# A decoder layer on one core: attention in half precision, tokens sorted by expert, feed-forward last

## The chip, the cores and the metric

The program runs on one core of a Trainium2 chip. The metric is device time in microseconds, from launch to the last output, the median of the runs of one kernel. A profiled execution has a span of its own, from the first to the last instruction, which is a little shorter than its time.

## The reference

x has 4 sequences of 256 tokens of 256 features. The layer adds three branches one after the other, each on a layer norm (LN) of the current x:

```
x = x + attn(LN(x))      # causal convolution of 3 taps to q, k, v of 64 each; q, k, v through
                         # wq, wk, wv to 8 heads of 64; softmax in blocks of 16 tokens; wo; proj_w
x = x + experts(LN(x))   # expert e = min(token_id // 3125, 3); W = ctx_2048[e], 256 x 256, for all
                         # three: y = (silu(x W^T) * (x W^T)) W^T for the tokens of that expert only
x = x + ffn(LN(x))       # 1024 wide; W_up, W_gate, W_down rounded to {-1, 0, 1} x mean(|W|);
                         # y = (silu(x Wu^T) * (x Wg^T)) Wd^T
```

Token numbers are drawn from 13 to 99985, so some 3% each fall to experts 0 to 2 and the rest to expert 3. Both kernels are written for any numbers.

## The kernel before

The five engines run programs written out by hand, and semaphores join them. A table (`uses`, made into a plan by `plan_banks`) says which of the eight banks of TensorE's result memory each product fills, in what order, and who must have read the bank before it is filled again. The 1024 tokens are two halves of 512, each 4 tiles of 128.

Values that need more than half precision are split into an f16 high part and an f16 remainder (`_hi`, `_lo`; "remainder" below), and a product of two such values is three f16 products. ScalarE writes high parts as it copies a bank out, VectorE remainders.

Attention, per half: LN (`stats_of`, `moments`, the inverse root, `normalise`), transposes (`transposes`), convolutions to k and v and to q (`conv`, 18 products of 512 columns each, L1135), a product for each of the 8 heads that turns q into t (`t_product`, L1155, f32), its copies to `t_hi` (ScalarE, L522) and `t_lo` (VectorE, L858), `scores` in blocks of 16 tokens (L1170 to L1172), softmax, `mixed_values` (L1190), `heads_out` (L1200) and `project` (L1209). Scales that keep numbers in f16's range come from maxima of the weights, in chains of one-column VectorE steps; `t_scale` is one. The inverse root is Newton's iteration, on VectorE or in 12 steps on Pool (`inverse_root`, L403 to L406).

Experts: there is no sorting. All 512 tokens of a half go through all 4 experts, each time multiplied by a mask of 0 and 1 (`mask_high`, `mask_low`, the latter mostly on Pool, L453). A half and an expert are two chunks of 128 hidden values. One chunk k is

```
for w, m in ((ctxT_hi, hm_hi[h]), (ctxT_lo, hm_hi[h]), (ctxT_hi, hm_lo[h])):   # up(k), L1330:
    for j in range(2):                                                         # 6 of 512 columns
        last = mm(o[:, :], w[:, j, e, P * r:P * r + P], m[:, e, j, :], ...)
```

then silu on ScalarE (L651), the product with the bank on VectorE (L1047), high part (L640) and remainder (L992), and `down(k)` with 12 products of 256 columns (L1363). There are 16 such chunks, and then 16 of the feed-forward: 8 products of 512 columns for up and gate (L1343) and 8 of 256 for down (L1363). `down` trails `up` by `LAG = 3` chunks. `add_down` (L1000) adds a half's result to `x_sb`, LN follows, and the output leaves by plain transfers from SyncE's and ScalarE's queues.

## Time and profile before

| | us |
|---|---|
| runs of the kernel | 189.84, 198.33, 198.3; median 198.3 |
| profiled execution: its time | 192.15 |
| profiled execution: its span | 190.4 |
| TensorE busy / VectorE busy | 169.6 / 147.3 |
| ScalarE busy / Pool busy | 92.3 / 74.7 |

The profile's page calls the engines PE (TensorE; PEld is its weight loading), DVE (VectorE), ACT (ScalarE), POOL (GpSimd) and SP (SyncE). The page's ends of matmuls are modelled: the duration printed for one is its way through the engine, and what one costs in a row of them is the distance from start to start. The granted clock is a share of TensorE's full speed, 2.4 GHz; the other level is 1.2 GHz.

### The profile page before, as it was taken

The numbers are of one execution on the slowest core, as the hardware profiler recorded it, in microseconds if no ns is written. First come the engines' busy times: TensorE is split into PE (matmuls) and PEld (weight loads), VectorE is DVE, ScalarE is ACT, GpSimd is POOL, SyncE is SP. The second block draws the span as 40 slices with busy tenths as digits, with TensorE's granted clock in tenths as the row PEclk, the third lists the DMA queues.
The fourth block names the chain that finished last, engine by engine and source line by source line (L and its number), as shares of the span: only waits on it lengthen the run. The fifth ranks groups of instructions, "written<-read, shape, count | busy, mean of one in ns | idle before, by whom it ended". The sixth has DMA issues, their size and how long they took to land. (4 is left out here: it accounts for less than half of the span.)

```text
span 190.4 us, 3270 instructions
## 1 busy us (share of the span) xinstructions
PE 169.6 (89%) x1184; PEld 110.0 (58%) x1184; DVE 147.3 (77%) x317; ACT 92.3 (48%) x149; POOL 74.7 (39%) x99
## 2 busy tenths in 40 slices
PE   3989885479999799999998996999899999999990
PEld 3946441125464489869745763666566566566670
DVE  4997459954899978787999799999673988577553
ACT  3279953202951637259645472444455346444530
POOL 7503127999999910000398349404200051000000
PEclk9999996978999759999999999999999999999999
DMA  5999892000000000000000000000000000004003
GB/s 175 308 346 348 245 255 50 0 0 2 0 3 0 3 0 3 0 2 3 2 0 0 0 3 0 0 3 0 0 2 0 3 0 2 3 0 110 0 0 110
DMA packets 11205, 9.45 MB, mean 50 GB/s; under 512 B 3571, under 2 KB 10739, under 8 KB 11190
## 3 DMA queue, kind: packets, MB, share of 16 engines
q1 hardware_dynamic: 10738, 8.72, 16.4%
q10 hardware_dynamic: 452, 0.53, 0.9%
q8 instruction: 9, 0.15, 0.3%
q14 instruction: 6, 0.05, 0.1%
HBM read 8.20 MB, written 1.05 MB: 49 GB/s over the span
## 5 line engine op out<-in xcount | busy, mean ns | idle before, releaser
L651 ACT ACTIVATE t_hi_st<-bank,sc 128x512 f32<-128x512 f32 x32 | 22.0, 688 | 39.8 <-PE bank L1343 20.7
L1047 DVE SCALAR_TENSOR_TENSOR v_bd<-bank,sc,t_hi_st 128x512 f32<-128x512 f32 x32 | 23.9, 747 | 13.5 <-PE bank L1343 13.0
L1363 PE MATMUL bank<-ctxT_hi,v_bd 128*128 128x256 f16 x128 | 23.6, 273 | 0.0
L992 DVE TENSOR_TENSOR v_bd<-v_bd 128x512 f16<-128x512 f32 x32 | 23.0, 719 | 0.1
L640 ACT ACTIVATE v_bd<-v_bd 128x512 f16<-128x512 f32 x32 | 19.9, 623 | 4.0 <-DVE v_bd L1047 4.0
L1135 PE MATMUL bank<-xT_st,mask 128*128 128x512 f16 (+1 forms) x72 | 18.7, 402 | 2.7 <-issue 2.6
L522 ACT ACTIVATE t_hi_st<-bank,sc 65x512 f16<-65x512 f32 x16 | 10.4, 681 | 18.0 <-DVE sc L913 10.3
L1155 PE MATMUL bank<-q_sb,A_sb 128*65 128x512 f32 x32 | 18.7, 681 | 0.3 <-DVE t_lo_st L858 0.3
L453 POOL TENSOR_TENSOR t_lo_st<-t_hi_st,mask 128x512 f16<-128x512 f16 x6 | 8.1, 1380 | 26.2 <-DVE t_hi_st L973 26.2
L403 POOL TENSOR_TENSOR root<-root 128x4 f32<-128x4 f32 x12 | 3.1, 256 | 38.3 <-DVE root L699 37.7
L1363 PE MATMUL bank<-ctxT_lo,v_bd 128*128 128x256 f16 x64 | 17.4, 272 | 0.0
L1343 PE MATMUL bank<-t_hi_st,upT 128*128 128x512 f16 x64 | 16.4, 379 | 0.0
L1343 PE MATMUL bank<-t_hi_st,gateT 128*128 128x512 f16 x64 | 16.4, 379 | 0.0
L1363 PE MATMUL bank<-downT,v_bd 128*128 128x256 f16 x128 | 16.1, 273 | 0.0
L1135 PEld LDWEIGHTS bank<-xT_st,mask 128*128 128x128 f16 (+1 forms) x72 | 7.2, 108 | 13.9 <-issue 7.9
L1363 PEld LDWEIGHTS bank<-downT,v_bd 128*128 128x128 f16 x128 | 12.5, 98 | 4.2
L1363 PEld LDWEIGHTS bank<-ctxT_hi,v_bd 128*128 128x128 f16 x128 | 12.5, 98 | 3.6 <-issue 0.5
L858 DVE SCALAR_TENSOR_TENSOR t_lo_st<-bank,sc,t_hi_st 65x512 f16<-65x512 f32 x16 | 11.2, 735 | 1.2 <-ACT t_hi_st L522 1.1
L453 POOL TENSOR_TENSOR gate_nat<-t_hi_st,mask 128x512 f16<-128x512 f16 x6 | 9.0, 1530 | 5.3 <-DVE t_hi_st L973 5.3
L1343 PEld LDWEIGHTS bank<-t_hi_st,gateT 128*128 128x128 f16 x64 | 6.3, 98 | 7.6
L1190 PEld LDWEIGHTS bank<-pT_sb,v_bd 128*128 128x128 f32 x64 | 9.3, 228 | 1.6 <-ACT pT_sb L531 1.1
L417 POOL TENSOR_TENSOR v_bd<-v_tok,blkmask 128x256 f32<-128x256 f32 x16 | 10.1, 676 | 0.0
(205 smaller groups left out, 356.1 us busy)
## 6 DMA issues: line engine op xcount, KB each, us to landing
v_bd<-in_x_dram SPq DMA_DIRECT2D x2, 512.0 KB, 5.5
up_nat<-in_w_up_dram SPq DMA_DIRECT2D x1, 1024.0 KB, 7.2
gate_nat<-in_w_gate_dram SPq DMA_DIRECT2D x1, 1024.0 KB, 9.5
down_nat<-in_w_down_dram SPq DMA_DIRECT2D x1, 1024.0 KB, 10.9
ctx_nat<-in_ctx_dram SPq DMA_DIRECT2D x1, 1024.0 KB, 6.9
x_sb<-in_x_dram SPq DMA_DIRECT2D x8, 128.0 KB, 3.7
out_dram<-x_sb SPq DMA_DIRECT2D x6, 128.0 KB, 2.4
convw_sb<-in_conv_w_dram SPq DMA_DIRECT2D x1, 576.0 KB, 5.4
```

The costliest lines, as they stand in the source:

```text
L417: nc.gpsimd.tensor_tensor(v_bd[:, TILES * h + i, :, b, :], v, m[:, :, b, :], ALU.mult).then_inc(vbd_ready, 1)
L453: nc.gpsimd.tensor_tensor(hm_lo[h][:, e, c, :], hT_lo[:, c, half], mask[:, e, half], ALU.mult).then_inc(mlo_ready, 1)
L522: nc.scalar.activation(t_hi[:, NB * h:NB * (h + 1), i, :], src, ACT.Copy, scale=col["t_scale"][0:W1]).then_inc(thi_ready, 1)
L640: nc.scalar.activation(hid_hi[:, k % HID, :], hid[:, k % HID, :], ACT.Copy).then_inc(hidhi_ready, 1)
L651: nc.scalar.activation(silu_sb[:, k % 2, :], src[:, :], ACT.Silu, scale=col["silu_x" if k < NX else "silu_f"]).then_inc(silu_ready, 1)
L858: nc.vector.scalar_tensor_tensor(t_lo[:, NB * h:NB * (h + 1), i, :], src, col["t_scale"][0:W1], t_hi[:, NB * h:NB * (h + 1), i, :], ALU.mu ...
L992: nc.vector.tensor_tensor(hid_lo[:, k % HID, :], hid[:, k % HID, :], hid_hi[:, k % HID, :], ALU.subtract).then_inc(hidlo_ready, 1)
L1047: nc.vector.scalar_tensor_tensor(hid[:, k % HID, :], src[:, :], col["hid_x" if k < NX else "hid_f"], silu_sb[:, k % 2, :], ALU.mult, ALU.m ...
L1135: last = mm(o[0:m, :].rearrange("p (n s) -> p n s", n=2), w[:, tap, c, cols], xs[:, c, 2 * h:2 * h + 2, tap:tap + S], start=(i == 0), stop ...
L1155: end(("t", h, i), mm(o[0:W1, :], A_sb[:, i, :], q_sb[:, NT * h:NT * (h + 1)], start=True, stop=True))
L1343: last = mm(o[:, :], w[:, j, P * c:P * c + P], m[:, j, NT * h:NT * (h + 1)], start=(n == 0), stop=(n == 3))
L1363: last = mm(o, lhs[:, k % HID, P * i:P * i + P], rhs, start=(c == 0 and m == 0 and i % 2 == 0), stop=(c == CHUNKS - 1 and m == len(pairs) ...
```

## The change

It is a rewrite of most of the kernel; these are its parts.

- Convolutions: the remainder of q's weights is stacked beside their high part, so that q needs 12 products of 128 rows where it needed 18 (`conv_q`). Biases are folded into the weights, scales come from sums of squares instead of maxima.
- `t_product`: two f16 products for one of f32; operands are stacked as 64 + 64 rows.
- `mixed_values`: the block mask is laid into the values once; 16 products of 32 rows each, on four row groups of TensorE's array.
- `heads_out`: tokens leave in rows, split in f16; `sort_heads` multiplies them by a 0/1 order (`order`), which sorts the half by expert; `project` in f16.
- Sorting: Pool compares the token numbers (`members`), TensorE counts places (`count_places`), VectorE writes the order (`ordering`). Pool finds each tile's first expert and the tiles in which an expert begins (`first_experts`, `pair_tables`). VectorE packs these 7 numbers of a half into one word (`table_code`), which TensorE and VectorE load into registers (`expert_numbers`, `edge_numbers`).
- x itself is gathered in sorted order by four indirect transfers per half, issued by Pool and added to the projection's bias (`gather_rows`); the result is scattered by eight (`scatter_rows`).
- Experts: a half is 7 passes (`PAIRS`): 4 tiles with their first expert, and 3 for experts 1 to 3, each in the tile where it begins. Two passes make a step of 512 columns. Rows that don't belong to the expert of a pass get a factor of 0 when the result is added (`add_expert`).
- The inverse root is one power on Pool (`root`).
- The order of work on every engine is written out: both halves of the experts are interleaved with the LN of the other half, and in the feed-forward, which stands last, input products (`ff_in`) run ahead over the eight banks and the two column halves of `ff_down` go separately.

```diff
-LAG = 3
+PAIRS = (((0, 0), (0, 1)), ((0, 2), (0, 3)), ((1, 1), (1, 2)), ((1, 3),))
+PER_HALF = 7
...
-                for n in range(3):
-                    step(nc.gpsimd.tensor_tensor(a, y, y, ALU.mult))
-                    step(nc.gpsimd.tensor_tensor(a, a, v, ALU.mult))
-                    step(nc.gpsimd.tensor_scalar(a, a, -0.5, 1.5, ALU.mult, ALU.add))
-                    step(nc.gpsimd.tensor_tensor(y if n < 2 else rstd[:, tiles], y, a, ALU.mult))
+                tell(root_ready, nc.gpsimd.tensor_tensor(rstd[:, tiles], var[:, tiles], minus_half[:, :], ALU.pow))
...
+            def gather_rows(h):
+
+                pool.wait_ge(dma["projb"], 16)
+                pool.wait_ge(rows_ready, h + 1)
+                for i in range(TILES * h, TILES * (h + 1)):
+                    pool.indirect_dma_start(out=x_sb[:, i, :], out_offset=None, in_=xrows,
+                                            in_offset=bass.IndirectOffsetOnAxis(ap=rows_i[:, i:i + 1], axis=0),
+                                            compute_op=ALU.add).then_inc(dma["rows"], 16)
+
+            def scatter_rows(h, i):
+
+                pool.wait_ge(down_used, 2 * PER_HALF + TILES * h + i + 1)
+                T = TILES * h + i
+                pool.indirect_dma_start(out=outrows, in_=x_sb[:, T, :], in_offset=None,
+                                        out_offset=bass.IndirectOffsetOnAxis(ap=rows_i[:, T:T + 1], axis=0)
+                                        ).then_inc(stored, 16)
...
             def t_product(h, i):
...
-                end(("t", h, i), mm(o[0:W1, :], A_sb[:, i, :], q_sb[:, NT * h:NT * (h + 1)], start=True, stop=True))
+                mm(o[0:W1, :], A_one[:, i, :], q_one[:, h], start=True, stop=False)
+                end(("t", h, i), mm(o[0:W1, :], A_two[:, i, :], q_two[:, h], start=False, stop=True))
...
+            def mixed_values(h):
                 pe.wait_ge(pT_ready, h + 1)
...
+                for i in range(TILES):
+                    for c in range(4):
+                        rows = slice(32 * c, 32 * c + 32)
+                        last = mm(o[c][:, P * i:P * i + P], v_par[h][rows, i, :, :].rearrange("p b w -> p (b w)"),
+                                  pT_sb[rows, i, :], start=True, stop=True, tile_position=(32 * c, 0))
...
+            def moe_up(k):
...
+                for m, (w, xs) in enumerate(((ctxT_hi, x_hi), (ctxT_lo, x_hi), (ctxT_hi, x_lo))):
...
+                    for j, (edge, t) in enumerate(PAIRS[g]):
+                        for r in range(2):
+                            for c in range(2):
+                                f = slice(P * r, P * r + P)
+                                if edge:
+                                    lhs, rhs = w[:, c, t, f], xs[:, c, bass.ds(edge_tile[h][t - 1], 1), :]
+                                else:
+                                    lhs, rhs = w[:, c, bass.ds(expert[h][t], 1), f], xs[:, c, t, :]
+                                last = mm(o[:, P * (2 * j + r):P * (2 * j + r) + P], lhs, rhs,
+                                          start=(m == j == r == c == 0), stop=(m == 2 and c == 1), skip_group_check=True)
...
+            def moe_down(k):
...
+                for j, (edge, t) in enumerate(PAIRS[g]):
                     n = 0
+                    for lhs, w in ((hid_hi, ctxT_hi), (hid_hi, ctxT_lo), (hid_lo, ctxT_hi)):
+                        for c in range(2):
+                            rhs = w[:, c, t, :] if edge else w[:, c, bass.ds(expert[h][t], 1), :]
+                            last = mm(o[:, D * j:D * j + D], lhs[:, k % HID, P * (2 * j + c):P * (2 * j + c) + P], rhs,
                                       start=(n == 0), stop=(n == 5))
```

How the instructions stand on the engines. First TensorE in the expert stage, before: one chunk's first part of 6 products of 512 columns, and the start of its second part (`v_bd` holds the hidden values, `t_lo_st` the masked input).

```order
L1330 MATMUL bank<-t_lo_st,ctxT_hi 128x512 x2
L1330 MATMUL bank<-t_lo_st,ctxT_lo 128x512 x2
L1330 MATMUL bank<-t_lo_st,ctxT_hi 128x512 x2
L1363 MATMUL bank<-ctxT_hi,v_bd 128x256
L1363 MATMUL bank<-ctxT_lo,v_bd 128x256
L1363 MATMUL bank<-ctxT_hi,v_bd 128x256 x2
```

The same place now, in the step of the second half's first two tiles (`ctx_nat` holds the input, `work` the hidden values): products of 128 columns, and ahead of each that picks its expert by a register one or more instructions that are no matmul.

```order
L1854 REGISTER_ALU
L1854 ISA
L1854 MATMUL bank<-ctx_nat,ctxT_hi 128x128
L1854 ISA
L1854 MATMUL bank<-ctx_nat,ctxT_hi 128x128
L1854 ISA
L1854 MATMUL bank<-ctx_nat,ctxT_hi 128x128
L1854 ISA
L1854 MATMUL bank<-ctx_nat,ctxT_hi 128x128
L1854 REGISTER_ALU x2
```

512 columns in one instruction became four of 128, with register work between them. Second, TensorE ahead of the first t product of half 0, before.

```order
L1135 MATMUL bank<-xT_st,mask 64x512 x18
L1084 MATMUL bank<-ident,ln_sb 128x128 x8
L1259 MATMUL bank<-ident,maxes 3x128
L1145 MATMUL bank<-ident,vT_sb 128x64 x4
L1263 MATMUL bank<-wsum,ones 128x3
L1155 MATMUL bank<-q_sb,A_sb 65x512
L1269 MATMUL bank<-mdiag,ones 128x3
```

The same place now, with what is waited for (L1668 is q's convolution, L1929 a scale, L1946 loads the expert words, L1598 is the transposition of half 1).

```order
L1668 MATMUL bank<-xT_st,conv_st 128x512 [waits wlo_ready,G_ready]
L1668 MATMUL bank<-xT_st,conv_st 128x512 x11
L1929 MATMUL bank<-mrow,ones 128x1 [waits row_max,yb_ready]
L1946 TENSOR_LOAD code [waits chosen_ready]
L1946 ISA x4
L1598 MATMUL bank<-ident,ln_sb 128x128 [waits rows_ready,ln_done,A_ready,A_hi_ready]
```

The load of the expert words, which waits for Pool's and VectorE's tables, moved in between the convolutions and everything that follows on TensorE. Third, Pool in the middle of the attention, before: it adds the projection's bias to x, which a plain transfer has brought, and masks values and hidden values.

```order
L442 TENSOR_TENSOR x_sb<-x_sb,projb_sb 128x1024 [waits loaded_x,loaded_projb]
L442 TENSOR_TENSOR x_sb<-x_sb,projb_sb 128x1024
L417 TENSOR_TENSOR v_bd<-v_tok,blkmask 128x4x64 [waits vtok_ready]
L417 TENSOR_TENSOR v_bd<-v_tok,blkmask 128x4x64 x7
L453 TENSOR_TENSOR t_lo_st<-t_hi_st,mask 128x512 [waits hlo_ready,mask_ready]
```

Pool at the same place now, the gather of half 0 to that of half 1.

```order
L631 DMA x_sb<-in_x_dram,rows_i 128x256 [waits rows_ready,loaded_projb,pool_scalar]
L631 DMA x_sb<-in_x_dram,rows_i 128x256 x3
L533 TENSOR_TENSOR rstd<-var,minus_half 128x4 [waits ln_seed]
L618 TENSOR_SCALAR sc<-means 128x1 [waits recips_ready,root_ready]
L619 TENSOR_SCALAR sc<-recips 128x1 [waits pool_scalar]
L620 TENSOR_SCALAR sc<-means 128x1 [waits pool_scalar]
L621 TENSOR_SCALAR sc<-sc,means 128x1 [waits pool_scalar]
L631 DMA x_sb<-in_x_dram,rows_i 128x256 [waits rows_ready,loaded_projb,pool_scalar]
```

The gather of half 1 stands behind half 0's second root, where before SyncE's queue loaded x in 8 plain transfers at the start.

## Rows read from the trace of the kernel before

**Rows 1.** Windows: length, busy PE, PEld, DVE, ACT, POOL, granted clock, DMA share, GB/s.

```profile
0.00:12.70 12.70, 8.59 (x58) 7.76 (x59) 9.83 (x40) 4.72 (x7) 6.15 (x17) 1.00 0.92 267
...
24.60:52.70 28.10, 21.41 (x76) 9.11 (x75) 20.26 (x55) 10.48 (x18) 24.14 (x13) 0.88 0.18 43
52.70:76.40 23.70, 22.35 (x297) 16.28 (x297) 21.46 (x25) 11.64 (x18) 14.59 (x10) 0.86 0.01 2
76.40:93.60 17.20, 16.84 (x127) 14.52 (x124) 13.93 (x39) 11.24 (x17) 0.06 (x1) 1.00 0.01 1
93.60:139.30 45.70, 42.54 (x275) 26.87 (x273) 42.08 (x79) 21.54 (x36) 24.19 (x36) 1.00 0.00 1
139.30:185.40 46.10, 46.10 (x299) 29.06 (x297) 30.68 (x60) 20.91 (x35) 3.19 (x12) 1.00 0.05 12
185.40:190.40 5.00, 0.44 (x4) 0.14 (x2) 1.66 (x4) 0.00 (x0) 0.00 (x0) 1.00 0.37 105
```

**Rows 2.** The chain that ended last, in order of time: start, duration, what.

```profile
136.70 1.29 PE bank L1330 x6
137.99 1.31 PE bank L1363 x12
139.30 1.73 PE bank L1343 x8
```

**Rows 3.** TensorE in order of time: start, duration, line, tiles, count.

```profile
55.35 1.05 PE L1155 MATMUL bank<-q_sb,A_sb 128*65 128x512 f32 x2
56.24 0.17 PE L1170 MATMUL bank<-k_hi,t_hi_st 65*128 65x16 f16 x1
...
73.11 1.06 PE L1225 MATMUL bank<-ident,tern 128*128 128x128 f16 x16
74.00 0.17 PE L1170 MATMUL bank<-k_hi,t_hi_st 65*128 65x16 f16 x1
```

**Rows 4.** TensorE in order of time, heads and mixed values.

```profile
76.42 3.70 PE L1200 MATMUL bank<-xT_st,G_sb 128*128 128x256 f32 x16
...
86.63 2.00 PE L1190 MATMUL bank<-pT_sb,v_bd 128*128 128x128 f32 x16
88.47 1.04 PE L1233 MATMUL bank<-ident,ctx_nat 128*128 128x128 f32 x8
```

**Rows 5.** Groups of instructions: busy us, mean ns, idle time before and its releaser.

```profile
L1047 DVE SCALAR_TENSOR_TENSOR v_bd<-bank,sc,t_hi_st 128x512 f32<-128x512 f32 x32 | 23.9, 747 | 13.5 <-PE bank L1343 13.0 <-ACT t_hi_st L651 0.3
...
L992 DVE TENSOR_TENSOR v_bd<-v_bd 128x512 f16<-128x512 f32 x32 | 23.0, 719 | 0.1
...
L858 DVE SCALAR_TENSOR_TENSOR t_lo_st<-bank,sc,t_hi_st 65x512 f16<-65x512 f32 x16 | 11.2, 735 | 1.2 <-ACT t_hi_st L522 1.1
...
L522 ACT ACTIVATE t_hi_st<-bank,sc 65x512 f16<-65x512 f32 x16 | 10.4, 681 | 18.0 <-DVE sc L913 10.3 <-PE bank L1155 7.6
...
L1000 DVE SCALAR_TENSOR_TENSOR x_sb<-bank,sc,x_sb 128x256 f32<-128x256 f32 x16 | 6.6, 476 | 0.9 <-PE bank L1363 0.9
...
L643 ACT ACT_TABLE_LOAD x1 | 1.3, 1283 | 0.0
```

**Rows 6.** VectorE, then Pool, in order of time around a layer norm.

```profile
128.21 1.40 DVE L681 BATCH_NORM_STATS2 stats<-x_sb 128x6 f32<-128x256 f32 x4
...
134.82 1.38 DVE L740 TENSOR_SCALAR ln_sb<-x_sb,mv,rstd 128x256 f32<-128x256 f32 x4 [1.77 <-POOL rstd L406]
...
130.58 0.20 POOL L403 TENSOR_TENSOR root<-root 128x4 f32<-128x4 f32 x1 [9.39 <-DVE root L699]
```

**Rows 7.** VectorE, then Pool, in order of time, where both are at work.

```profile
31.95 3.71 DVE L851 SCALAR_TENSOR_TENSOR k_lo<-k_sb,sc,k_hi 64x512 f16<-64x512 f32 x1
...
31.41 5.44 POOL L424 TENSOR_SCALAR tern<-up_nat,sc 128x2048 f16<-128x2048 f32 x1 [1.29 <-DVE sc L840]
...
102.13 0.57 POOL L403 TENSOR_TENSOR root<-root 128x4 f32<-128x4 f32 x1 [0.51 <-DVE root L699]
```

**Rows 8.** Transfers by tile: KB each, median us from issue to landing.

```profile
out_dram<-x_sb SPq DMA_DIRECT2D x6, 128.0 KB, 2.4
```

More of the change, by code:

```diff
@@ L1044, in _, with product @@
+            def product(k):
+                moe = STEP[k][0] == "moe"
+                n = width(k)
+                src = filled(dve, ("mup" if moe else "gate", k))
                 dve.wait_ge(silu_ready, k + 1)
@@ new lines, in _ @@
+            hid_low(2)
+            product(3)
+            normalise(2, 1, range(0, 4))
+            hid_low(3)
+            add_expert(0)
+            add_expert(1)
+            ln_low(2, 1, 0)
+            ln_low(2, 1, 1)
+            add_expert(2)
+            add_expert(3)
+            product(4)
+            stats_of(3, 0, range(0, 4))
+            hid_low(4)
+            moments(3, 0)
+            product(5)
+            normalise(3, 0, range(0, 4))
+            hid_low(5)
+            product(6)
@@ new lines, in _ @@
+            ln_low(3, 0, 0)
+            ln_low(3, 0, 1)
+            product(7)
+            hid_low(6)
+            hid_low(7)
+            add_expert(4)
+            add_expert(5)
+            product(8)
+            hid_low(8)
+            product(9)
+            product(10)
+            add_expert(6)
+            hid_low(9)
+            hid_low(10)
+            add_expert(7)
+            product(11)
+            stats_of(3, 1, range(0, 4))
+            moments(3, 1)
+            hid_low(11)
@@ new lines, in row_numbers @@
+            def row_numbers(h):
+                o = begin(("rows", h))
+                pe.wait_ge(order_ready, TILES * (h + 1))
+                pe.wait_ge(row_of_ready, 1)
+                for c in range(TILES):
+                    for i in range(TILES):
+                        last = mm(o[:, c:c + 1], order[h][:, i, P * c:P * c + P],
+                                  row_of[:, TILES * h + i:TILES * h + i + 1], start=(i == 0), stop=(i == TILES - 1))
+                end(("rows", h), last)
```

2320 lines of the change are left out of this document (1429 added, 891 removed), and 11 rows, old and new, of the table uses.

## The prediction, made before the change was run

> **What bounds the kernel now.** I read the busy time by stage first [rows 1], then the chain of work that ended last in order of time [rows 2]. TensorE is busy for 169.6 of 190.4 us and nearly alone on the chain. The expert stage (93.6 to 139.3) and the feed-forward (139.3 to 185.4) are as long as their matmuls: a chunk of the expert stage is 6 products of 512 columns and 12 of 256, 1.29 + 1.31 = 2.60 us, and a chunk of the feed-forward is 8 products of 512 and 8 of 256, 1.73 + 8/12 x 1.31 = 2.60 us [rows 2]. Sixteen of each are 41.6 us. VectorE is busy for 42.1 us of the expert stage's 45.7, so it is close behind there, and for 30.7 of 46.1 in the feed-forward [rows 1]. Between 24.6 and 52.7 TensorE has 6.7 us of gaps and VectorE 7.8: ScalarE's copies of the t products stand idle 10.3 us for a scale that VectorE works out and 7.6 us for TensorE [rows 5]. The granted clock was 0.88 and 0.86 of full in the two stretches from 24.6 to 76.4, which mix the 1.2 and 2.4 GHz levels, and 1.00 from 76.4 on [rows 1].
>
> **The expert stage.** Before, every token goes through all four experts. Now each half of 512 sorted tokens has 4 tiles with one expert each and 3 more passes for tiles in which experts meet: 7 passes of 128 tokens instead of 16 (4 experts by 4 tiles). A pass is 12 products of 128 columns and 6 of 256. Sixteen f16 products of 128 columns took 74.00 - 73.11 = 0.89 us, 0.056 each, weight load and all [rows 3], so the first part costs 12 x 0.056 = 0.67. The six of 256 cost 1.31 / 2 = 0.65 [rows 2]. Fourteen passes are 18.5 us against 41.6: TensorE loses 23.1 us of work. The stage then no longer hangs on TensorE. On VectorE, between the first product and the last LN remainder ahead of the feed-forward, I count 7 products (0.66, start to start), 6 remainders (0.60), one attention add (1.28), two LN statistics, their moments and normalisations (2 x 3.3), 7 expert adds of 0.42 and three LN remainder pairs of 1.28: 4.6 + 3.6 + 1.3 + 6.6 + 2.9 + 3.8 = 22.8 us. To that come the first expert product and ScalarE's turn with its table load of 1.28 ahead of it (2.7 in all) and the turn from a normalisation through TensorE and ScalarE back (2): 27.5. The durations are those of [rows 5, 6], less the 0.08 us by which chained ones overlap. So 45.7 becomes 27.5, and the term is -18.
>
> The selected expert is a register, and 146 register and shape instructions now stand between these matmuls (114 in the first part, 32 in the second). No row has one. The nearest is the score product, 96 of which took 76.42 - 74.00 = 2.42 us with their loads, 0.025 each [rows 3, 4]; 146 of those are 3.7 us, and at four times that 14.6. TensorE has 27.5 - 18.5 = 9 us free in the stage, so 0 to 5 show; I take 1.
>
> **Feed-forward.** The same 16 x 2.60. What is left of the expert stage in front of it (three second parts and one first) is about 3.6 us, where before it was 3 x 1.31, and a transposition of 0.9 stays in it: 46.1 becomes 46. The order lets eight input products run ahead over eight banks. I followed the banks through the table: each is free in time as long as VectorE needs 1.3 us for a chunk in which TensorE needs 2.6, so I cost it at 0.
>
> **Attention.** Sixteen t products in f32 cost 56.24 - 55.35 = 0.89 us [rows 3]; now each is two f16 products of 512 columns, 2 x 0.216 = 0.43 [rows 2]. That takes 7.3 us from TensorE; query convolutions of 12 instead of 18 products per half take 2 x 6 x 0.22 = 2.6. Mixed values stay 16 f32 products per half, of 32 rows instead of 128; eight took 88.47 - 86.63 = 1.84, 0.23 each [rows 4]. I leave them at that price; nothing but a parallel run of row tiles could lower it, by at most 7.4 x 3/4 = 5.5 us. The sort product (8 of 512 columns, 1.7 us) eats what the cheaper projection gives.
> But a half's t products also need 8 copies of 0.68 on ScalarE and 8 remainders of 0.70 on VectorE [rows 5], 5.6 us beside TensorE's 3.5, so they are bound there. Laid out by the new order on each engine: the convolutions start at about 15.5 instead of 12.7, since the weights' scale now comes after ScalarE's norm and seven VectorE steps of 0.2; the first t product at 34, held by the expert words (Pool's chain of some 30 steps of 0.28), by two weight sums on ScalarE and the score weights; the scores of half 0 at 43 instead of 52.7. The scale that cost 10.3 us is gone; what is late next is VectorE. From there to the end of half 1's scores I find 23 us, all VectorE (softmax, 8 remainders, key, context and query remainders, two order tiles, the first rounding pass), as before 23.7. Two more rounding passes (4.4), softmax, adds, statistics and normalisation make the next stage 16 instead of 17.2. So the expert stage starts at 82 instead of 93.6: -11.6. Bounds: 0, if the front gains nothing, to -14.
>
> **LN roots.** On Pool twelve steps took from 130.5 to 134.8 [rows 6]; now one power each. No row has a power; between 0.2 (a step) and 2 us I take 0.5. It is in the stages above.
>
> **Gather and scatter.** x comes through four indirect transfers per half that Pool issues, and the result goes out through eight; before, SyncE's and ScalarE's queues took 2.4 us to landing for one of 128 KB [rows 8]. No row shows an indirect one; Pool's part may be 0.3 to 5 us each. I take 1.2. In the middle the second half's gather starts after half 0's root in Pool's queue, at about 79, and lands at 86; VectorE, behind whose add everything else is queued, asks for it at 89. Hidden, unless one costs over 2. At the end two of the last four are issued beside the last products: the tail grows from 5.0 to 6.5.
> "Who may hold the port" bears on Pool. A VectorE remainder of k took 3.71 us beside a Pool pass of 5.44 [rows 7] where its like of the t products took 0.74 [rows 5]. The Trainium skill (SBUF — State Buffer, section "SBUF: two separate sides") says that VectorE and GpSimd share one port pair under an exclusive lock, and that GpSimd's descriptor writing starves behind VectorE's two-port operations; by that rule the long Pool passes that this change removes help VectorE, and the gather suffers. The row agrees with the first; no run yet shows the second.
>
> **Sum.** 82 + 27.5 + 46 + 6.5 = 162, plus 1 for registers. More waiting on TensorE than before may cost clock: the two stretches at 0.87 hold 43.8 us of its work, and such a clock over the 18.5 us of the expert stage and the transpositions would be about 3, which I add: span 166. The profiled run took 192.15 for a span of 190.4, so 168. The median of the runs is 198.3, two of three being 6 us above the profiled one; I carry 2 of that over: 170.
>
> **Rivals.** (a) Everything at full clock, the row tiles in parallel (-4), registers hidden: 170 - 3 - 1 - 2 - 4 = 160, down to 155. For it: the clock was 1.00 for 110 us [rows 1]. The Trainium skill (TensorEngine Tiling (Array Packing), "Key Properties") says different tiles can load and multiply in parallel; with that the mixed values cost 1.9 instead of 7.4, of which I count 4 on the path. No row tests it. (b) The front gains nothing: Pool's chain of small steps, each with a wait, delays the expert words, and TensorE stands in front of them with the whole first half behind. Such a step took 0.57 at a place where VectorE was busy, against 0.20 [rows 6, 7]; 30 of them 0.4 longer are 12 us: 182, with the registers' 5 up to 187. (c) Indirect transfers are the bound. The tail holds three or four, the gather four in a row. At T us each the cost over my sum is 4 (T - 1.2) at the end and 4 (T - 1.2) - 3 in the middle: T = 4.8 gives 170 + 26 = 196, no change; over 5.7 it is slower than 202. Against it: Pool would have to spend as long on 128 row addresses as on a pass over 2048 columns, 5.44 [rows 7]. (d) The skipping does not pay, since the chain of one chunk (TensorE, ScalarE, VectorE, ScalarE, VectorE, TensorE: some 4 us) is exposed at each of 8 steps: +8, 178. The order keeps two or three steps in flight, against it.
>
> **Chances.** Forecast with (d), 163 to 179: 0.55. (a), 153 to 163: 0.20. (b), 179 to 190: 0.18. (c) 0.07, half of it beyond 202. The range 155 to 187 holds about 0.8. About 2% is what a measurement of this kernel can tell: faster than 194.3 in all but part of (c), 0.93; within 2% 0.03; slower 0.04.
>
> **What would show it.** TensorE's expert matmuls near 18.5 us in a stage of 27; the feed-forward at 2.60 per chunk without gaps; the first t product at 34 and the expert stage at 82; one power in place of twelve steps; the last scatter 6 to 7 us behind the last matmul. Wrong would make it: a clock far under 0.87 in the long middle, a power or an indirect transfer of several us, register steps of 0.1 us and more, or an engine order that I followed wrongly, which is likeliest between 15 and 43 us.

## The result: 169.2 us, and the profile after

| | before | changed | forecast |
|---|---|---|---|
| median, us | 195.3 (4 runs, 189.8 to 198.3) | 169.2 (4 runs, 168.8 to 169.7) | 170, range 155 to 187 |
| ratio | | 0.886, 95% interval 0.875 to 0.897 | |
| profiled span | 190.4 | 167.8 | 166 |

Some executions of every kernel are disturbed and take some per cent longer at a lower granted clock; the ratio (169.2 to 191.1, the middle of 189.8 and 192.3) and all times of the experiments below leave them out, but the profiles of numbers 8, 9, 11 and 12 are of such ones.

The kernel is faster, by about what the sum gave. The parts of the sum were less good than its end, so the span is laid out by stage first; the busy times of before are in [rows 1]. Windows of the changed kernel: stretch, length, busy us (instructions) of PE, PEld, DVE, ACT and POOL, granted clock, DMA share, GB/s.

```profile
7.90:21.20 13.30, 11.67 (x71) 9.26 (x72) 7.65 (x29) 8.64 (x18) 8.29 (x18) 0.50 1.13 320
...
43.10:53.40 10.30, 9.37 (x134) 5.58 (x133) 8.85 (x16) 8.52 (x12) 6.74 (x4) 0.83 0.38 53
...
45.33:48.74 3.41, 3.41 (x17) 1.23 (x14) 2.68 (x4) 2.58 (x2) 2.80 (x3) 0.50 0.51 68
...
53.40:63.20 9.80, 7.83 (x149) 5.76 (x149) 9.70 (x15) 9.80 (x18) 0.00 (x0) 0.96 0.01 3
...
62.70:76.00 13.30, 13.30 (x131) 11.48 (x131) 5.93 (x14) 5.61 (x7) 0.00 (x0) 0.50 0.00 1
...
63.20:85.84 22.64, 22.30 (x245) 19.07 (x245) 11.28 (x32) 12.65 (x19) 3.99 (x7) 0.72 0.01 1
...
99.90:103.20 3.30, 3.30 (x18) 2.85 (x16) 3.30 (x10) 1.00 (x2) 0.00 (x0) 0.51 0.00 0
...
85.84:115.65 29.81, 26.72 (x260) 21.56 (x259) 21.99 (x55) 12.88 (x21) 7.03 (x5) 0.94 0.14 20
115.65:160.68 45.03, 45.03 (x284) 27.32 (x281) 32.57 (x63) 20.85 (x35) 6.20 (x6) 1.00 0.04 13
160.68:167.80 7.12, 0.00 (x1) 0.00 (x0) 0.88 (x2) 0.00 (x0) 2.99 (x4) 0.79 0.21 74
```

| stage | before | forecast | changed |
|---|---|---|---|
| first t product | 24.6 | 34 | 33.9 |
| scores of half 0 begin | 52.7 | 43 | 43.0 |
| scores of half 1 end | 76.4 | 66 | 63.1 |
| expert stage begins | 93.6 | 82 | 85.8 |
| expert stage lasts | 45.7 | 27.5 + 1 (registers) + 3 (clock) | 29.8 |
| feed-forward lasts | 46.1 | 46 | 45.0 |
| from the last matmul | 5.0 | 6.5 | 7.1 |

So 7.8 us came from the start and the attention, 15.9 from the experts and 1.1 from the feed-forward, and 2.1 were given back at the end: 22.7, where the spans differ by 22.6 (the rest is rounding). These shares are read from where the stages begin and end; no run undoes the sorting or the convolutions by themselves.

TensorE of the changed kernel in order of time: start, duration, line, tiles, shape, count, and in brackets the idle time ahead and who ended it. L1687 is the first t product, L1741 the head outputs (half 0, then half 1), L1722 the mixed values (half 0 with `wqT`, half 1 with `wvT`), L1868 a second expert part.

```profile
33.93 0.38 PE L1687 MATMUL bank<-q_one,A_one 128*65 128x512 f16 x1 [0.54 <-DVE q_two L1129]
...
58.61 1.17 PE L1722 MATMUL bank<-pT_sb,wqT 32*128 32x128 f32 x32 [1.16 <-DVE t_lo L1136]
...
64.27 7.09 PE L1741 MATMUL bank<-G_sb,xT_st 64*128 64x64 f32 x64
...
75.25 1.53 PE L1722 MATMUL bank<-pT_sb,wvT 32*128 32x128 f32 x32
...
79.70 3.79 PE L1741 MATMUL bank<-G_sb,xT_st 64*128 64x64 f32 x64
...
98.91 0.38 PE L1868 MATMUL bank<-ctxT_hi,work 128*128 128x256 f16 x2 [2.12 <-DVE work L1246]
```

The 64 records of a half's head outputs took 7.09 us at 1.2 GHz and 3.79 at 2.4. Before, a half's head outputs took 3.70 us at 2.4 [rows 4], so this part gained nothing by its new form. The mixed values of half 1 began at 1.2 GHz and ended at 2.4 (the clock rose at about 76.0); those of half 0 ran at 2.4 throughout. Pool of the changed kernel in order of time: the row of k, a power (it stood as twelve steps in [rows 6]), a gather, two scatters. Behind it VectorE: the word of experts is ready, and the add that needs half 1's gathered rows.

```profile
14.48 3.41 POOL L525 TENSOR_SCALAR k_hi<-ones,sc 1x1024 f16<-1x1024 f32 x1 [3.70 <-DMA ids_sb<-in_ids_dram]
...
80.75 1.05 POOL L533 TENSOR_TENSOR rstd<-var,minus_half 128x4 f32<-128x4 f32 x1 [29.40 <-DVE var L1071]
...
89.51 1.55 POOL L631 DMA_INDIRECT x_sb<-in_x_dram,rows_i  x1 [0.30 <-issue]
...
159.80 0.97 POOL L639 DMA_INDIRECT out_dram<-x_sb,rows_i  x1 [10.33 <-DVE x_sb L1275]
...
163.62 0.96 POOL L639 DMA_INDIRECT out_dram<-x_sb,rows_i  x1 [0.30 <-issue]
```

```profile
28.67 0.16 DVE L1391 CAST code<-code_f 1x2 int32<-1x2 f32 x1
...
94.97 1.40 DVE L1222 SCALAR_TENSOR_TENSOR x_sb<-bank,sc,x_sb 128x512 f32<-128x512 f32 x2
```

### The profile page after: what moved, and what is told of

It is laid out like the page before. It is cut to its first block, busy times and chain, and to the rows that moved or that the text cites. A ratio compares the mean times of both kernels' runs of the same rounds, so it can differ in the third digit from the quotient of the medians.

```text
span 167.8 us, 3785 instructions
## 1 busy us (share of the span) xinstructions
PE 148.3 (88%) x1307; PEld 105.9 (63%) x1307; DVE 114.6 (68%) x289; ACT 92.3 (55%) x157; POOL 50.4 (30%) x98
## 3 DMA queue, kind: packets, MB, share of 16 engines
HBM read 8.60 MB, written 1.05 MB: 57 GB/s over the span
## 4 chain that ended last, share of the span: by engine, by line
PE 65%; DVE 10%; POOL 6%; DMA 5%; issue 4%; ACT 4%; ACTq 3%; DVEq 0%; POOLq 0%
PE bank L1885 16%; PE bank L1902 8%; PE bank L1741 6%; DMA ids_sb<-in_ids_dram 5%; PE bank L1854 5%; PE bank L1868 4%; PE bank L1653 3%; PE bank L1598 2%; POOL out_dram L639 2%; PE bank L1687 2%; POOL k_hi L525 2%; PE bank L1688 2%; PE bank L1668 2%; PE bank L1753 2%; DVE stats L1060 2%
## 5 line engine op out<-in xcount | busy, mean ns | idle before, releaser
L826 ACT ACTIVATE work<-work 128x512 f16<-128x512 f32 (+1 forms) x24 | 14.4, 609 | 19.1 <-DVE work L1240 18.8
L1240 DVE SCALAR_TENSOR_TENSOR work<-bank,sc,w_st 128x512 f32<-128x512 f32 (+1 forms) x24 | 17.2, 726 | 9.3 <-PE bank L1885 3.0
L818 ACT ACTIVATE w_st<-bank,sc 128x512 f32<-128x512 f32 (+1 forms) x24 | 15.8, 665 | 13.2 <-PE bank L1854 7.0
L1246 DVE TENSOR_TENSOR work<-work 128x512 f16<-128x512 f32 (+1 forms) x24 | 15.5, 664 | 3.7 <-ACT work L826 3.5
L1885 PE MATMUL bank<-ctx_nat,upT 128*128 128x512 f16 x64 | 15.6, 379 | 0.0
L1885 PE MATMUL bank<-ctx_nat,gateT 128*128 128x512 f16 x64 | 15.4, 379 | 0.0
L1902 PE MATMUL bank<-downT,work 128*128 128x256 f16 x128 | 15.2, 273 | 0.0
L1902 PEld LDWEIGHTS bank<-downT,work 128*128 128x128 f16 x128 | 12.3, 98 | 3.0 <-DVE work L1246 0.7
L631 POOL DMA_INDIRECT x_sb<-in_x_dram,rows_i x8 | 13.1, 1633 | 2.9 <-issue 1.8
L1868 PE MATMUL bank<-ctxT_hi,work 128*128 (+1 forms) x56 | 10.4, 287 | 2.4 <-DVE work L1246 2.4
L1854 PE MATMUL bank<-ctx_nat,ctxT_hi 128*128 128x128 f16 (+1 forms) x112 | 11.1, 221 | 0.5 <-issue 0.2
L1598 PE MATMUL bank<-ident,ln_sb 128*128 128x128 f32 x48 | 8.4, 328 | 2.9 <-DVE ln_sb L1082 2.4
L1741 PE MATMUL bank<-G_sb,xT_st 64*128 64x64 f32 x128 | 10.9, 346 | 0.0
L1741 PEld LDWEIGHTS bank<-G_sb,xT_st 64*128 64x128 f32 x128 | 10.6, 258 | 0.3 <-issue 0.2
```

What stands on the lines that cost most here:

```text
L631: pool.indirect_dma_start(out=x_sb[:, i, :], out_offset=None, in_=xrows, in_offset=bass.IndirectOffsetOnAxis(ap=rows_i[:, i:i + 1], axis=0 ...
L818: nc.scalar.activation(silu_sb[:, k % 2, 0:n], src[:, 0:n], ACT.Silu, scale=col["silu_x" if moe else "silu_f"]).then_inc(silu_ready, 1)
L826: nc.scalar.activation(hid_hi[:, k % HID, 0:n], hid[:, k % HID, 0:n], ACT.Copy).then_inc(hidhi_ready, 1)
L1240: stt(hid[:, k % HID, 0:n], src[:, 0:n], col["hid_x" if moe else "hid_f"], silu_sb[:, k % 2, 0:n], ALU.mult, ALU.mult).then_inc(hid_ready, 1)
L1246: tt(hid_lo[:, k % HID, 0:n], hid[:, k % HID, 0:n], hid_hi[:, k % HID, 0:n], ALU.subtract).then_inc(hidlo_ready, 1)
L1598: last = nc.tensor.transpose(o[c][:, P * i:P * i + P], ln_sb[:, TILES * h + i, P * c:P * c + P], ident[:, :])
```

## The experiments

All are edits of the changed kernel but the last. Their times are medians and stand against the 169.2 us of the changed kernel, which ran in a job of its own; the kernel before, run beside them, took 190.1 to 190.8 us there. The runs behind one median lie 0.2 to 2.1 us apart, and stages that an edit doesn't touch moved by up to 1.5 us from profile to profile, so a difference under about 1 us says nothing and one of 3 us is good to about 1.

**1. Constants for registers (const_experts).**

```diff
-                                    lhs, rhs = w[:, c, bass.ds(expert[h][t], 1), f], xs[:, c, t, :]
+                                    lhs, rhs = w[:, c, 3, f], xs[:, c, t, :]
...
             ctx_bound()
-            expert_numbers()
```

> The changed kernel with constants in place of TensorE's registers: every tile's expert is taken as 3 and the edge passes are taken at tiles 0 to 2, so tokens of other experts get wrong values; TensorE neither waits for nor loads the expert words. In the changed kernel the 168 products of 128 columns took about 14.6 us where 168 x 0.056 are 9.4. Theory A, register work lies on the path (TensorE is busy for 27 of the expert stage's 30 us): those products fall to about 9.4 us and the kernel gets 3 to 5 us faster. Theory B, VectorE's chain holds the stage, as the prediction counted: the products get shorter, gaps take their place, 0 to 1.5 us faster. And the start: if the expert words hold the first t product, as the prediction said, it starts earlier than 33.9 by over 0.5 us; if VectorE's remainder of q holds it, it stays within 0.3.

165.6 us, 3.6 less: theory A by the time, with less behind it than it seems. Groups of TensorE in the expert stage, busy us and mean ns; first the changed kernel, then this one.

```profile
L1854 PE MATMUL bank<-ctx_nat,ctxT_hi 128*128 128x128 f16 (+1 forms) x112 | 11.1, 221 | 0.5 <-issue 0.2
L1868 PE MATMUL bank<-ctxT_hi,work 128*128 (+1 forms) x44 | 8.2, 291 | 2.4 <-DVE work L1246 2.4
L1854 PE MATMUL bank<-ctx_nat,ctxT_lo 128*128 128x128 f16 (+1 forms) x56 | 6.1, 217 | 0.0
```

```profile
L1854 PE MATMUL bank<-ctx_nat,ctxT_hi 128*128 128x128 f16 x112 | 8.4, 219 | 0.8 <-DVE ctx_nat L1229 0.5 <-ACT ctx_nat L804 0.4
L1868 PE MATMUL bank<-ctxT_hi,work 128*128 128x256 f16 x44 | 7.6, 272 | 4.5 <-DVE work L1246 4.5
L1854 PE MATMUL bank<-ctx_nat,ctxT_lo 128*128 128x128 f16 x56 | 4.4, 219 | 0.0
```

And the expert stage of this run as a whole:

```profile
84.34:111.37 27.03, 21.10 (x259) 18.02 (x258) 21.62 (x54) 12.57 (x21) 7.09 (x5) 1.00 0.15 21
```

The duration of one product is the same; what shrinks is the time that a row of them holds the engine, 17.2 to 12.8 us. The stage went from 29.8 to 27.0, and the wait for VectorE grew from 2.4 to 4.5. But this stage had no stretch at 1.2 GHz any more, where the changed kernel's has 3.3 us, and that alone is up to 1.6 of the 2.8. So what the register work itself costs on the path lies between 1.1 and 2.8 us here; whether the clock stayed up because of the edit, no run tells. The other 1.5 us of the profile were won ahead of the stage (it began at 84.3 instead of 85.8): the stretch at 1.2 GHz from 45.3 to 48.7 was not there, and number 7, which changes nothing at that place either, lacks it too. The first t product came at 33.6 instead of 33.9 and still waited for q's remainder, so the expert words had not held it.

```profile
33.56 0.38 PE L1687 MATMUL bank<-q_one,A_one 128*65 128x512 f16 x1 [1.02 <-DVE q_two L1129]
```

**2. t products at the price of f32 (t_twice).**

```diff
                 mm(o[0:W1, :], A_one[:, i, :], q_one[:, h], start=True, stop=False)
+                mm(o[0:W1, :], A_two[:, i, :], q_two[:, h], start=False, stop=True)
+                mm(o[0:W1, :], A_one[:, i, :], q_one[:, h], start=True, stop=False)
```

> The changed kernel with each pair of t products issued twice, so that a t product costs TensorE 0.86 us, the price that it had in f32 (0.89). Same result. Theory A, the t stage is held by ScalarE's copies (0.70) and VectorE's remainders (0.67): from 0.70 to 0.86 per t, 8 x 0.16 = 1.3 us longer per half at most, minus what the fuller TensorE gives back in clock in the stretch from 62.7 to 76 us, which ran at half clock in the changed kernel: between 6 faster and 3 slower, with the stretch at full clock if it is the idle time at 57 to 61 that cost it. Theory B, TensorE's time there is on the path one to one: 16 x 0.43 = 6.9 us slower, clock as before.

172.1 us, 2.9 more, where one to one would be 6.9: inside theory A's range. Counted from the first t product, half 0's scores came 2.6 us later, of 3.4 that were added ahead of them, and the expert stage began 3.8 later. The stretch at 1.2 GHz from 45.3 to 48.7 was not there, which can have given back up to 1.7, so ScalarE and VectorE cover between a third and somewhat over half of what f16 saves, and in half 0 only a quarter: there TensorE holds the path. Theory A's second half fell. From 56.0 to 66.3 TensorE was busy for 9.6 of 10.3 us, and the clock went down in half 1's scores all the same:

```profile
56.00:66.33 10.33, 9.62 (x147) 6.46 (x146) 8.60 (x12) 8.95 (x15) 0.00 (x0) 1.00 0.01 2
...
64.00:66.00 2.00, 1.75 (x70) 1.78 (x71) 2.00 (x3) 2.00 (x6) 0.00 (x0) 1.00 0.01 4
66.00:68.00 2.00, 2.00 (x39) 1.75 (x35) 1.88 (x4) 2.00 (x3) 0.00 (x0) 0.58 0.03 8
```

**3. Work where TensorE waited (fill_mid).**

```diff
+            def keep_busy(o, n):
+                for _ in range(n):
+                    mm(o[0:W1, :], A_one[:, 0, :], q_one[:, 0], start=True, stop=True)
...
                 o = begin(("s", h))
+                if h:
+                    keep_busy(o, 4)
```

> The changed kernel with products whose result is overwritten, put where TensorE waited: 5 of 512 columns before the second half's first t product, 6 before its last, 4 before its scores, 8 before the third second part of the experts. Same result. In the changed kernel the clock was at 1.2 GHz from 62.7 to 76.0 us and from 99.9 to 103.2, after stretches in which TensorE had waited. Theory A, these waits cost the clock and TensorE is the path behind them: both stretches at full clock, 13.3/2 + 3.3/2 less, minus up to 2 us by which the fillers come late: 4 to 8 us faster. Theory B, the clock falls all the same, or VectorE is next: between 1 faster and 2 slower.

166.3 us, 2.9 less: theory A in kind, under its 4 in size. The later stretch at 1.2 GHz (99.9 to 103.2) is gone, and the one before it begins at about 66.4 instead of 62.7 and ends at 73.3 instead of 76.0 (by the mean clock of the two windows that hold its ends), 6.9 us instead of 13.3. It began although TensorE had been busy without a gap since 50:

```profile
50.00:66.40 16.40, 16.40 (x237) 11.82 (x235) 15.21 (x25) 15.73 (x24) 1.49 (x1) 1.00 0.12 18
...
64.00:66.00 2.00, 2.00 (x37) 2.00 (x36) 1.93 (x4) 2.00 (x2) 0.00 (x0) 1.00 0.03 8
66.00:68.00 2.00, 2.00 (x26) 2.00 (x26) 1.60 (x4) 0.86 (x2) 0.00 (x0) 0.61 0.00 0
72.00:74.00 2.00, 2.00 (x35) 1.19 (x32) 0.00 (x0) 0.60 (x1) 0.00 (x0) 0.68 0.00 0
```

**4. Newton's root again (newton).**

```diff
-                tell(root_ready, nc.gpsimd.tensor_tensor(rstd[:, tiles], var[:, tiles], minus_half[:, :], ALU.pow))
+                for n in range(3):
+                    stepped(ptt(a, y, y, ALU.mult))
+                    stepped(ptt(a, a, v, ALU.mult))
+                    stepped(pts(a, a, -0.5, 1.5, ALU.mult, ALU.add))
...
```

> The changed kernel with the inverse root by Newton's iteration again: two more VectorE steps and 12 Pool steps of about 0.28 us in place of one power, which took 1.04 us. Same result. Each of six roots is some 2.7 us longer. Theory A, the roots of layer norms 2 and 3 of half 0, and of layer norm 2 of half 1, are on the path, while TensorE has other work at the rest: 3 to 7 us slower. Theory B, all are hidden beside TensorE's work: under 1 slower. As the prediction had it (0.5 for a power in place of 4.3), the part was worth what this run shows.

182.5 us, 13.3 more, beyond both theories. VectorE's waits for Pool's roots, us in all, times and longest, in the changed kernel and now:

```profile
DVE ln_sb L1082 <- POOL rstd L533: 3.6, 5, 1.2
```

```profile
DVE ln_sb L1097 <- POOL rstd L541: 17.1, 6, 3.5
```

That is 13.5 us more over six roots, and the span grew by 12.6: nearly all of it was on the path. It was 2.9 us late at the first t product (36.8), 4.5 at the expert stage (90.4) and 10.1 at the feed-forward (125.8), and the last root, which theory A had called covered, made it 12.1 (the transposition behind it at 145.75 instead of 133.62).

**5. Comparisons ahead of the row of k (members_first).**

```diff
-            key_rows()
             members()
+            key_rows()
```

> The changed kernel with one swap in Pool's order: the comparisons of token numbers (which waited behind it) go ahead of the step on one partition and 1024 elements that writes a row of k (3.4 us, at 14.5). Same result. The chain of waits of the changed kernel runs through that step into the counting products at 19.8. Theory A, the chain is right: the counting products could start up to 3.4 us earlier, and the first t product with them, 1 to 3 us faster. Theory B, TensorE is busy with the convolutions till 19.65 anyway, at half clock, and waited 0.15 for Pool: within 0.5 of the changed kernel.

170.0 us, 0.8 more and no gain: theory B, if its 0.5 is read with the spread of the runs. The counting products came at 19.4 instead of 19.8, and TensorE waited 0.94 us further on for VectorE. Moving the step of 3.4 us that stood in the chain of waits was worth nothing by itself.

**6. The start filled too (fill_all).** The edits of 3 and 5, `warm_up(18)` for `warm_up(12)`, and `warm_up(8)` behind the first transpositions.

> The changed kernel with the fillers of the third run (in the middle and in the expert stage), the swap on Pool, and fillers at the start: 18 warm-up products instead of 12, and 8 more behind the first transpositions. Same result. At the start the clock was at 1.2 GHz from 7.9 to 21.2, behind a stretch in which TensorE waited 2.3 us. Theory A: the clock stays at 2.4 GHz, 11.7 to 21.2 becomes about 5 us of work instead of 9.5, and with Pool out of the way the first t product comes 2 to 4 us earlier: 160 to 164 in all. Theory B: the start is held by VectorE's and Pool's chains of small steps, and only the middle's gain stays: 165 to 167.

166.8 us: theory B. The counting products came 2.6 us earlier and the first t product 0.9 later. What holds it stands on VectorE, in order of time, and behind it on TensorE:

```profile
23.99 1.38 DVE L1082 TENSOR_SCALAR ln_sb<-work,mv,rstd 128x256 f32<-128x256 f32 x4 [2.48 <-POOL rstd L533]
25.29 0.15 DVE L1302 TENSOR_REDUCE pa<-bank 128x1 f32<-128x3 f32 x1
```

```profile
25.50 1.12 PE L1801 MATMUL bank<-ident,ctx_nat 128*128 128x128 f32 x4 [2.33 <-DVE pa L1302]
```

The second root stood on Pool behind the row of k, and behind VectorE's wait for it stood the scale of the score weights. TensorE waited 2.33 us for that, and its clock was at 1.2 GHz from 25.4 to 28.8, in the convolutions ahead of the first t product; so a part of the lateness is clock.

**7. Plain transfers out (plain_out).**

```diff
-            scatter_rows(0, 0)
...
+            for T in range(2 * TILES):
+                sp.wait_ge(down_used, 2 * PER_HALF + T + 1)
+                sp.dma_start(out.rearrange("n s d -> (n s) d")[P * T:P * T + P, :], x_sb[:, T, :]).then_inc(stored, 16)
```

> The changed kernel with the result written by eight plain transfers from SyncE's queue in place of eight indirect ones on Pool; the rows leave in sorted order, so they stand in the wrong places. At the end the last four indirect ones started 1.27 us apart from 159.8 on, while VectorE's last adds ended at 161.7. Theory A, their spacing is the tail: the last transfer starts at 161.9 instead of 163.6, 1.5 to 2.5 us faster. Theory B, the landing of the last one is the tail whatever issues it: 0 to 1 us.

164.5 us, 4.7 less. VectorE's last pair of adds, in the changed kernel and in this one:

```profile
160.79 0.88 DVE L1275 SCALAR_TENSOR_TENSOR x_sb<-bank,sc,x_sb 128x256 f32<-128x256 f32 x2 [0.87 <-PE bank L1902]
```

```profile
159.47 0.88 DVE L1270 SCALAR_TENSOR_TENSOR x_sb<-bank,sc,x_sb 128x256 f32<-128x256 f32 x2 [0.87 <-PE bank L1897]
```

From its start to the end it took 3.13 us (159.47 to 162.60) where the changed kernel took 167.80 - 160.79 = 7.01, so the tail is 3.9 of it; the rest lies ahead of the tail (expert stage at 84.7 instead of 85.8), where nothing was changed, and where the stretch at 1.2 GHz from 45.3 to 48.7 was not there. Theory A named the right thing and priced it too low: to the spacing come Pool's 0.97 for the last one and its landing, 2.4 against 1.8.

**8. Row groups one after the other (rows_serial).**

```diff
-                for i in range(TILES):
-                    for c in range(4):
+                for c in range(4):
+                    for i in range(TILES):
```

and likewise `b` outermost in `heads_out`.

> The changed kernel with the loops turned in the mixed values and in the head outputs: all products of one row group of TensorE's array one after the other, instead of the groups in turn. The same products, the same result. In the changed kernel 16 products of 32 rows took 1.46 us, 0.09 each, where eight of 128 rows had taken 0.23 each, and 64 products of 64 rows 3.7 us at full clock. Theory A, products on different row groups run side by side when they alternate: without it 0.23 each for the first, 3.7 instead of 1.5 us a half, and up to 7.4 instead of 3.7 (14 instead of 7 at half clock) for the second: 6 to 14 us slower. Theory B, a product of fewer rows is simply cheaper: within 1.

183.2 us, 14.0 more: theory A. Its profiled execution took 187.7, so only rows at the same clock are compared. The mixed values of half 0 ran at 2.4 GHz in both kernels (1.17 us in the changed one), the head outputs of half 0 at 1.2 (7.09 us):

```profile
57.14 2.79 PE L1722 MATMUL bank<-pT_sb,wqT 32*128 32x128 f32 x32 [1.16 <-DVE t_lo L1136]
...
63.57 13.12 PE L1741 MATMUL bank<-G_sb,xT_st 64*128 64x64 f32 x64
...
80.58 5.13 PE L1722 MATMUL bank<-pT_sb,wvT 32*128 32x128 f32 x32
```

Four row groups in turn gave a factor of 2.4, two gave 1.85. (The last row, half 1's mixed values, was at 1.2 GHz throughout and has no counterpart: the 1.53 us of the changed kernel are half at 1.2 and half at 2.4.) One after the other the 16 products of 32 rows took 0.17 us each, less than the 0.23 of 128 rows before, so theory B holds a part of it. And not all of the 14.0 is the products themselves: at 2.4 GHz they would be some 3.0 longer per half for the head outputs and 1.6 for the mixed values, 9 in all (an estimate from these rows), and the rest is that TensorE stayed at 1.2 GHz for longer, from 61.4 to 88.7 and from 92.1 to 105.8:

```profile
61.40:88.70 27.30, 27.30 (x195) 24.76 (x192) 7.54 (x17) 7.99 (x11) 0.00 (x0) 0.50 0.00 1
92.12:105.77 13.65, 13.65 (x70) 12.18 (x69) 2.64 (x6) 3.70 (x8) 6.97 (x7) 0.50 0.28 38
```

**9. The start alone, with the root out of Pool's queue (front3).** The warm-ups of 6, and on Pool:

```diff
-            key_rows()
             members()
+            root(1, 1)
             causality()
             parities()
-            root(1, 1)
             first_experts()
             pair_tables()
+            key_rows()
```

> The changed kernel with the start alone altered: 18 warm-up products and 8 more behind the first transpositions, and on Pool the token comparisons and the second root ahead of everything that they waited behind; the step of 3.4 us that writes a row of k goes behind the tables. Same result. In the run with fillers everywhere TensorE got to the counting products 2.6 us earlier (17.2 for 19.8) and the first t product still came at 34.9 for 33.9, with VectorE waiting 2.5 us for the second root, which stood on Pool behind that step. Theory A, the chain Pool root, VectorE normalisation, VectorE scale holds the start once TensorE is fast: the root comes at 18 instead of 23, the first t product at 31 to 32.5, 1.5 to 3 us faster. Theory B, something further on (the sum of weights on ScalarE, the query products) holds it: the first t product within 0.5 of 33.9, no change.

166.6 us, 2.6 less: theory A. The start is read from number 10, which begins alike and whose profile agrees with its times. The edit has three parts (the warm-ups, the comparisons and the root); the root's move by itself was not run.

**10. Start and middle (best_fill).** The edits of 9 and 3.

> The start of the run before this one together with the fillers in the middle and in the expert stage. Same result. Theory A, the two gains add up: 162 to 165. Theory B, the middle's chains of VectorE take up what the start wins: 166 to 168, as with the middle's fillers alone (166.3).

163.5 us, 5.7 less than the changed kernel and the fastest that gives the full result: theory A, 2.6 + 2.9 = 5.5. The first t product came 2.1 us earlier, and the clock was 0.96 over the span instead of 0.89:

```profile
31.80 0.38 PE L1695 MATMUL bank<-q_one,A_one 128*65 128x512 f16 x1 [0.63 <-DVE q_two L1129]
```

```profile
62.00:70.00 8.00, 8.00 (x88) 6.84 (x90) 3.65 (x10) 2.92 (x6) 0.00 (x0) 0.57 0.00 0
70.00:110.00 40.00, 37.95 (x416) 29.56 (x409) 28.82 (x74) 21.18 (x35) 11.05 (x11) 1.00 0.11 15
```

**11. Wide products among the narrow ones (best_heads).**

```diff
                 for i in range(H):
+                    if h == 0 and i % 2 == 0:
+                        keep_busy(ahead[0], 1)
```

> The same with one filler of 512 columns ahead of every fourth group of 64 x 64 products in the first half's head outputs, four in all, 0.9 us. With the middle's fillers alone the clock still went to 1.2 GHz for 6.5 us, from 66.8 on, in the middle of those products. Theory A, these narrow products themselves let the clock fall, even without a wait: with wide ones among them it holds, 3.2 - 0.9 = 2.3 us less than without. Theory B, it falls all the same: 1 us more than without.

165.9 and 167.9 us, 3.4 more than number 10: theory B, and worse than its 1 us. The profiled execution took 169.4, so its rows count for less than the times; in it the clock went down inside the filled products and stayed down till about 77:

```profile
60.00:62.00 2.00, 2.00 (x69) 1.97 (x66) 1.92 (x4) 2.00 (x3) 0.00 (x0) 1.00 0.04 8
64.00:66.00 2.00, 2.00 (x17) 1.62 (x16) 1.66 (x4) 1.05 (x2) 0.00 (x0) 0.50 0.00 0
76.00:78.00 2.00, 2.00 (x33) 1.79 (x30) 0.15 (x1) 0.72 (x2) 0.00 (x0) 0.76 0.00 0
```

**12. The power alone, in the kernel before (before_power).**

```diff
-                for n in range(3):
-                    step(nc.gpsimd.tensor_tensor(a, y, y, ALU.mult))
...
+                nc.gpsimd.tensor_tensor(rstd[:, tiles], v, minus_half[:, :], ALU.pow).then_inc(newton, NEWTON)
```

> The kernel before with one part of the change alone: one power on Pool in place of twelve Newton steps, in the four roots that Pool works out (and without VectorE's two seed steps there). Same result. The changed kernel got 15 us slower with Newton's steps; theory A says that this is so because its expert stage hangs on the turn from VectorE's statistics through the root and back, while before the change TensorE had other work: four roots 3 us shorter each, of which VectorE waited 6.1 us in all, give 0 to 3 us. Theory B, a root is worth 2.5 us wherever it stands: 4 x 2.5 = 10 us faster.

187.5 us (187.0 and 188.0) against 190.5 of the kernel before in the same job (eight runs, 189.7 to 192.5), ratio 0.983 (0.972 to 0.993): about 3 us for four roots, theory A. The same edit was worth 13 us for six in the changed kernel, 2.2 a root instead of 0.7.

## Why the prediction was right, and which of its steps were not

**The sum.** The stages by themselves missed by more than their sum: the expert stage began 3.8 us late and was 1.7 shorter than its 31.5, the feed-forward was 1.0 shorter, the tail 0.6 longer, so that 166 became 167.8. From the profiled time of 168 (measured 169.6) I had carried 2 us over to the median, since two of the three runs of before lay 6 us above the profiled one. The four runs of the changed kernel lie within 0.9 us of each other, so nothing was to be carried over, and that the 170 came within 1 us of 169.2 is in part luck.

**The experts, -18 forecast.** 45.7 to 29.8 is -15.9. The count of VectorE's work, 22.8 us, was right (22.0 busy), as was the price of the products without registers. That the stage "no longer hangs on TensorE" was half right: TensorE waited 2.1 us for VectorE once, but it was busy for 26.7 of 29.8 us, more than VectorE. The step "TensorE has 27.5 - 18.5 = 9 us free in the stage, so 0 to 5 show; I take 1" was wrong in its premise. It left out the projection and the transpositions, the register work was 4.4 us rather than 3.7, and 3.3 us ran at 1.2 GHz, so that 3.1 us were free. Number 1 puts what shows of the registers at 1.1 to 2.8 us in the stage, inside the 0 to 5 and above the 1.

**The clock, +3 forecast, in the wrong place.** I had laid it over the expert stage. There 3.3 us ran at 1.2 GHz, 1.6 lost. But from 62.7 to 76.0 all was at 1.2 GHz, with TensorE busy throughout: some 6.6 lost, about what the stage ahead of the experts went beyond the forecast (22.7 for 16). I had called that stage VectorE's; there TensorE was busy for 22.3 of 22.6 us and VectorE for 11.3, so TensorE was the bound, and that the 16 fits what TensorE would have needed at 2.4 GHz (22.3 - 6.5, an estimate) is luck. The stage before that came out 2.9 shorter than my 23 (VectorE was busy 8.85 + 9.70 = 18.6 us of 20.1, so I had counted work twice or too long). The start ran at half clock from 7.9 to 21.2, where the kernel before stood at 1.00 (to 12.7 by [rows 1], and on to 24.6 by its trace); the hand-laid 34 included nothing for that and was met all the same. Errors of 2.9 and 6.7 us of opposite sign in part cancelled, so the 166 is better than its working.

**"The first t product at 34, held by the expert words"**: the time is right, the cause is not. The words were ready at 28.8 and number 1, without them, moved it by 0.3. The chain of waits runs through TensorE at half clock (to 21.4), VectorE's scale of the score weights, the two weight sums on ScalarE (28.0 to 30.0), which the forecast had named beside the words, and VectorE's q remainder. Behind these, as numbers 6, 9 and 10 together make likely, stood the second root in Pool's queue. Rival (b) had looked for Pool's chain at the words; the chain mattered at another member.

**The power, 0.5 taken within 0.2 to 2**: 1.01 to 1.42 us, in the middle 1.05. The prediction had put the whole part "in the stages above" and so never said what it was worth: 13 us in the changed kernel (number 4), with the order of the row groups the largest of what was tested by undoing it.

**Mixed values "left at that price"** (3.7 us a half, rival (a) otherwise): row groups do run in parallel. A half's mixed values took 1.17 us at 2.4 GHz, 2.5 less than the 3.7, of which the turns are 1.6 and the fewer rows 0.9 (number 8). With the head outputs the turn of the loops is worth 14 us against the same products in the other order, but against the kernel before the head outputs gained nothing (3.79 us for 3.70 at 2.4 GHz). I had given the head outputs no term; in that other order they would have needed one of 3 us a half. The Trainium skill (TensorEngine Tiling (Array Packing), "Key Properties") says that different tiles can load and multiply in parallel; number 8 agrees, with a factor of 2.4 for four groups and 1.85 for two. So rival (a)'s mechanism came true and its 160 did not, since the clock, and in smaller part the registers, took the gain.

**t products in f16.** "Bound there" by ScalarE and VectorE holds in part: of 6.9 us added to TensorE 2.9 showed, with up to 1.7 given back by the clock, and of half 0's 3.4 us 2.6 showed (number 2).

**Gather and scatter.** Pool's part was 1.55 to 1.84 us for a gather and 0.97 for a scatter, 1.2 taken. The gather in the middle was hidden, as forecast: issued by 91.1, and the add that needs it began at 94.97 straight behind other work. The tail was 7.1 for 6.5. Rival (c) needed 4.8 us each and is out. That Pool's descriptor writing would suffer beside VectorE did not show: the first four gathers, beside a VectorE busy for 8.85 of 10.3 us, took 1.55 to 1.83, and the later four 1.55 to 1.66. This is no test of the rule that the prediction took from the Trainium skill (SBUF — State Buffer, "SBUF: two separate sides"): it speaks of VectorE's two-port operations, and no view here marks them.

**Feed-forward.** 46 forecast, 45.0, without a gap. The eight banks did as the table said. **Rival (d)** did not come: 2.1 us of one wait, not 8.

What stays open: why the clock goes down inside the narrow products of half 1's scores and half 0's head outputs. Waiting ahead of them makes it earlier and longer (number 3), but with TensorE busy it goes down too (number 2, and number 3 after 16.4 us without a gap), and wide products laid among them don't hold it (number 11). Open is also what the warm-ups and the root's move each gave of number 9's 2.6 us.

## What to carry to other kernels

When the engine that was the bound loses work, price every small serial step again: the same edit was worth 3 us for four roots before and 13 for six after. A step that the chain of waits names is worth moving only together with what ends just behind it (number 5 alone gave nothing, number 9, with warm-ups beside it, gave 2.6). And count on the bound engine not only the work that is moved but everything that stays in the stage.

## What the runs showed of the hardware

- One kernel, 64 records of the same form in each half: 7.09 us at 1.2 GHz and 3.79 at 2.4. Four stretches were at the lower level (7.8 to 21.4, 45.3 to 48.7, 62.4 to 76.0 and 99.9 to 103.4), 34.1 of 167.8 us; the first began where TensorE had just waited 2.3 us, the third 1.8 us into the narrow products of the scores.
- The clock also fell behind 16.4 us in which TensorE was busy without a gap (number 3).
- 16 f32 products of 32 rows and 128 columns at 2.4 GHz: 1.17 us with the four row groups in turn, 2.79 one group after the other. 64 records of 64 rows at 1.2 GHz: 7.09 and 13.12 us with two groups.
- A product that picks its operand by a register cost about 4.4 us over 168 of them, 0.026 each on average, with the single product's duration unchanged (221 against 219 ns).
- On Pool a power over 128x4 took 1.01 to 1.42 us against 0.20 for an ordinary step, and a step over one partition and 1024 elements 3.41 us.
- An indirect transfer of 128 rows held Pool 1.55 to 1.84 us with an add at the target and 0.97 to 1.08 without, 0.30 apart in each case.
